# High and low part of the neighbour product made in the projection loop instead of in front of the edge sums

### What does this kernel compute?

```python
# N = 6250 nodes, D = 256, E = 106250 edges (src, dst), sorted by dst
xn  = layernorm(x)
agg = segment_sum(xn[dst], src, N)             # every edge adds a neighbour's row
mean = agg / maximum(segment_sum(1, src, N), 1)
gnn = xn @ W1.T + b1 + mean @ W2.T + b2        # the kernel sums y = xn @ W2.T instead of xn
x1  = x + gnn + linear_attention(xn)           # 8 heads, elu(q)+1, elu(k)+1
out = x1 + relu(expert_top1(layernorm(x1)))    # 32 experts, each row goes to one
```

### What was edited?

The split moves to where y still lies in PSUM, in the projection loop. ScalarE's one copy of y and z becomes two, and its copy of y rounds to the high part; VectorE gets one subtraction of 125 x 256 each turn for the low part. The table has rows of 512 numbers, low and high, and the gathers bring both. The passes over the gathered windows (52 on ScalarE, 39 on GpSimd, 13 on VectorE) are gone. Windows from number 25 on lie over buffers of the attention, so their gathers wait for its progress. The expert weights are loaded over the windows at other points of the last block.

```diff
-    y_table = nc.dram_tensor("y_table", [N, D], F32).ap()
+    y_table = nc.dram_tensor("y_table", [N, 2 * D], F32).ap()
...
-                act.copy(yz[:, par], ps[0:NB, 4 + par, :]).then_inc(a_y, 1)
+                act.copy(yt[:, par, D:2 * D], ps[0:NB, 4 + par, 0:D]).then_inc(a_hi, 1)
+                wait(act, v_base, s - 1)
+                act.copy(z[:, par], ps[0:NB, 4 + par, D:2 * D]).then_inc(a_y, 1)
...
+            def low(s, par):
+
+                v.wait_ge(a_hi, s + 1)
+                v.wait_ge(a_y, s + 1)
+                v.tensor_tensor(yt[:, par, 0:D], ps[0:NB, 4 + par, 0:D], yt[:, par, D:2 * D].bitcast(F32), ALU.subtract).then_inc(v_lo, 1)
...
-                          (AHEAD + 3, NS, xt_low), (0, NG, hot_block), (1, NG, sum_rank), (AHEAD + 4, NS, keys), (0, NG, count_own), (0, NG, values), (1, NG, hot_rank)],
+                          (AHEAD + 3, NS, xt_low), (0, NG, hot_block), (1, NG, sum_rank), (AHEAD + 4, NS, keys), (0, NG, count_own), (0, NG, values), (1, NG, hot_rank), (AHEAD + 4, NS, low)],
...
                 for g in range(NG):
+                    if g >= FREE:
+                        gp.wait_ge(v_qs, min(-(-((g + 1) * YW - NG * D) // (2 * D)), G))
                     window(g)
...
-                gp.wait_ge(v_qs, G)
-                gp.memset(y_hi[:, :, D:D + 2].bitcast(F32), 1.0).then_inc(p_one, 1)
-                for w in range(NG):
-                    if w % SHARE:
-                        gp.wait_ge(a_hi, w + 1)
-                        gp.tensor_tensor(y_lo[:, w, :], y_raw[:, w, :], y_hi[:, w, 0:D].bitcast(F32), ALU.subtract).then_inc(p_lo, 1)
...
-                        pe.matmul(ps[0:NB + 1, 2 + h, 0:D + 2], w, y_hi[:, g, :], start=(first and t == 0), stop=False)
-                        mm = pe.matmul(ps[0:NB + 1, 2 + h, 0:D], w, y_lo[:, g, :], start=False, stop=(last and t == 1))
+                        pe.matmul(ps[0:NB + 1, 2 + h, 0:D + 2], w, yy[:, g, D:YW], start=(first and t == 0), stop=False)
+                        mm = pe.matmul(ps[0:NB + 1, 2 + h, 0:D], w, yy[:, g, 0:D], start=False, stop=(last and t == 1))
...
-                        mine = (2 * q + 1) // SHARE + 1
-                        pe.wait_ge(v_lo, mine)
-                        pe.wait_ge(p_lo, 2 * q + 2 - mine)
+                        for k in range(2 * q // WL, (2 * q + 1) // WL + 1):
+                            pe.wait_ge(w_in[k], 16 * min(WL, NG - k * WL))
...
-                    for w in (2 * q, 2 * q + 1):
-                        if w % SHARE == 0:
-                            low(w)
```

More of the change, by code:

```diff
@@ L27 @@
 TWICE = NG * GE - E
-W1_AT = -(-NE * (D + 1) // D)
+YW = 2 * D + 2
+W1_AT = -(-NE * (D + 1) // YW)
+FREE = 25
 PG = 80
@@ L36 @@
 WL = 5
-LEAD = 5
-SHARE = 4
 BEHIND = 2736
@@ L186, in gps_layer @@
         hm0 = rt("hm0", [128, 128])
+        yt = rt("yt", [NB, 2, 2 * D], F32R)
         routing.close()
-        y_raw = routing.enter_context(nc.sbuf_tensor("y_raw", [128, NG, D], F32))[:]
+        yy = rt("yy", [128, NG, YW], F32R)
         routing.close()
-        y_lo = sb("y_lo", [128, NG, D], F32R)[:]
+        w2_sb = rt("w2_sb", [128, NE, D + 1])[0:H + 1]
+        w1_sb = rt("w1_sb", [128, 2, NE, H])
+        routing.close()
+        grow = rt("grow", [128, UN, YW])
+        routing.close()
+        sb("first_windows", [128, NG * D])
         phase = ExitStack()
@@ L210, in gps_layer @@
         qf_all = pb("qf_all", [NB, NS, D])
-        yz = pb("yz", [NB, 2, 2 * D])
+        z = pb("z", [NB, 2, D])
         wp_sb = pb("wp_sb", [128, 2, D])
@@ L227, in gps_layer @@
         phase.close()
-        y_hi = pb("y_hi", [128, NG, D + 2], F32R)
+        pb("last_windows", [128, NG * (D + 2)])
         cnt_T = [pb(f"cnt_T{k}", [128, 2, 2, 128], F32R) for k in range(2)]
@@ L236, in gps_layer @@
         phase.close()
-        flat = y_raw.rearrange("p g d -> p (g d)")
-        w2_sb = flat[0:H + 1, 0:NE * (D + 1)].rearrange("p (e d) -> p e d", d=D + 1)
-        w1_sb = flat[:, W1_AT * D:W1_AT * D + 2 * NE * H].rearrange("p (c e h) -> p c e h", c=2, h=H)
         xs = pb("xs", [128, XB, 2, XR])
@@ L288, in gps_layer @@
         ixb = pb("ixb", [128, 2, UN // 2], U32)
-        grow = pb("grow", [128, UN, D + 1])
         oneh = pb("oneh", [128, 2, PASS * NB])
@@ L331, in gps_layer @@
             "r_oh", "r_pre", "pe_rk", "r_prod", "r_r", "r_ohr", "v_val", "pe_rt", "a_rv", "r_ready"))
-        p_lo, a_hi, v_lo, v_o, pe_a, a_cn, pe_d, v_cm, v_cr, v_ev, x1_ready = (sem(n) for n in (
-            "p_lo", "a_hi", "v_lo", "v_o", "pe_a", "a_cn", "pe_d", "v_cm", "v_cr", "v_ev", "x1_ready"))
+        a_hi, v_lo, v_o, pe_a, a_cn, pe_d, v_cm, v_cr, v_ev, x1_ready = (sem(n) for n in (
+            "a_hi", "v_lo", "v_o", "pe_a", "a_cn", "pe_d", "v_cm", "v_cr", "v_ev", "x1_ready"))
         v_cols = sem("v_cols")
@@ L378, in store_y @@
             def store_y(s, par):
-                sp.wait_ge(a_y, s + 1)
-                sp.dma_start(y_v[:, bass.ds(s, 1), :], yz[:, par:par + 1, 0:D]).then_inc(y_out[par], 16)
+                sp.wait_ge(a_hi, s + 1)
+                sp.wait_ge(v_lo, s + 1)
+                sp.dma_start(y_v[:, bass.ds(s, 1), :], yt[:, par:par + 1, :].bitcast(F32)).then_inc(y_out[par], 16)
             run(sp, NS, [(0, store_y)])
@@ L396, in _ @@
             with sp.If(fast == 1):
-                sp.wait_ge(pe_d, NI * QP)
+                sp.wait_ge(pe_d, (NI - 1) * QP + (W1_AT * YW + 2 * NE * H) // (2 * YW) + 1)
             sp.dma_start(w1_sb, w1).then_inc(s_ew, 16)
@@ L460, in add_root @@
                 gp.wait_ge(a_xn, s + 1)
-                gp.tensor_tensor(x_sb[:, s, 0:D], x_sb[:, s, 0:D], yz[:, par, D:2 * D], ALU.add).then_inc(v_base, 1)
+                gp.tensor_tensor(x_sb[:, s, 0:D], x_sb[:, s, 0:D], z[:, par], ALU.add).then_inc(v_base, 1)
             def add_exponents(s, par):
@@ L488, in window @@
                 gp.sem_inc(alone_gp, 1)
-                gp.indirect_dma_start(y_raw[:, g, :], None, y_table,
+                gp.indirect_dma_start(yy[:, g, 0:2 * D], None, y_table,
                                       bass.IndirectOffsetOnAxis(ap=window_ix[:, g:g + 1], axis=0)).then_inc(w_in[g // WL], 16)
@@ L497, in _ @@
             with gp.If(fast == 1):
+                gp.memset(yy[:, 0:FREE, 2 * D:YW].bitcast(F32), 1.0).then_inc(p_one, 1)
                 for g in range(NG):
+                    if g >= FREE:
+                        gp.wait_ge(v_qs, min(-(-((g + 1) * YW - NG * D) // (2 * D)), G))
                     window(g)
+                gp.memset(yy[:, FREE:NG, 2 * D:YW].bitcast(F32), 1.0).then_inc(p_one, 1)
             def add_bias(g):
@@ L504, in add_bias @@
                 gp.tensor_tensor(pair, pair, bias[0:NB].rearrange("p (a d) -> p a d", a=1).to_broadcast([NB, 2, D]), ALU.add).then_inc(p_b, 1)
-            with gp.If(fast == 1):
-                gp.wait_ge(v_qs, G)
-                gp.memset(y_hi[:, :, D:D + 2].bitcast(F32), 1.0).then_inc(p_one, 1)
-                for w in range(NG):
-                    if w % SHARE:
-                        gp.wait_ge(a_hi, w + 1)
-                        gp.tensor_tensor(y_lo[:, w, :], y_raw[:, w, :], y_hi[:, w, 0:D].bitcast(F32), ALU.subtract).then_inc(p_lo, 1)
             gp.wait_ge(v_at, G)
@@ L530, in _ @@
                 gp.memset(dst2[:], 0).then_inc(s_c, 1)
-                gp.memset(grow[:], 1.0).then_inc(s_c, 1)
+                gp.memset(grow[:, :, 2 * D:YW], 1.0).then_inc(s_c, 1)
                 gp.iota(nodes[:], [[1, PASS], [NS, NB]], base=0, channel_multiplier=0,
@@ L550, in gather @@
                             gp.sem_inc(alone_gp, 1)
-                            gp.indirect_dma_start(grow[:, kk, 0:D], None, y_table,
+                            gp.indirect_dma_start(grow[:, kk, 0:2 * D], None, y_table,
                                                   bass.IndirectOffsetOnAxis(ap=ixb[:, hf, k:k + 1], axis=0)
@@ L682, in kv_act @@
                 act.wait_ge(pe_yz, s + 1)
-                wait(act, v_base, s - 1)
                 if isinstance(s, int):
@@ L707, in keep_turned @@
                 act.copy(qsT[:, par].rearrange("p c n -> p (c n)"), ps[:, 2 + par, 0:500]).then_inc(a_qt, 1)
[L709 to L713, removed]
             act.wait_ge(r_fit, 1)
             fast = act.value_load(fits[0:1, 0:1], min_val=0, max_val=1)
[L717 to L724, removed]
+            run(act, G, [(0, keep_turned)], peel=8)
             def counts(n, par):
@@ L739, in _ @@
                 for q in range(QP):
-                    for w in range(2 * (G - LEAD + q), min(2 * (G - LEAD + q) + 2, NG)):
-                        high(w)
                     counts(q, q % 2)
@@ L835, in kvyz @@
                 project(ps[0:NB, 0, 256:512], par, wq_h, wq_l).then_inc(pe_q, 1)
+                wait(pe, a_hi, s - 1)
                 wait(pe, a_y, s - 1)
+                wait(pe, v_lo, s - 1)
                 project(ps[0:NB, 4 + par, :], par, wyz_h, wyz_l).then_inc(pe_yz, 1)
@@ L950, in ready @@
```

(16 more changed lines are left out.)

### Where does the old version spend its time?

How to read it: one execution, slowest core, us unless ns; L and a number is a source line. 1 busy time by engine, 2 the same in 40 slices (tenths; PEclk the granted TensorE clock), 3 DMA queues, 4 the chain that set the end, 5 groups by cost and what they waited for, 6 DMA issues and landing times.

```text
span 1405.2 us, 34540 instructions
## 1 busy us (share of the span) xinstructions
PE 1304.9 (93%) x9990; PEld 1176.2 (84%) x9990; DVE 1140.2 (81%) x4228; ACT 688.8 (49%) x1533; POOL 476.6 (34%) x687
## 2 busy tenths in 40 slices
PE   1999999998987999999999999999999999985995
PEld 0888888887766999999999999999999999974773
DVE  5999999998999778777888888888877778863773
ACT  1566666664343444444444444444444444432773
POOL 4233333333786022222222222222222222222775
PEclk9999999999897999999999999999999999985997
DMA  9300000000328200000000000000000000043651
GB/s 221 59 22 22 20 20 22 22 22 23 102 90 232 73 9 8 7 7 7 7 7 8 7 7 7 7 7 13 10 7 7 7 7 7 8 128 100 192 174 39
DMA packets 61982, 61.46 MB, mean 44 GB/s; under 512 B 22626, under 2 KB 56378, under 8 KB 61749
## 3 DMA queue, kind: packets, MB, share of 16 engines
q1 hardware_dynamic: 41702, 39.47, 11.2%
q0 software_dynamic: 12736, 19.80, 4.7%
q10 hardware_dynamic: 7504, 1.74, 0.6%
HBM read 30.97 MB, written 34.04 MB: 46 GB/s over the span
## 4 chain that ended last, share of the span: by engine, by line
PE 85%; DVE 9%; issue 3%; DMA 1%; POOL 1%; DVEq 0%; ACT 0%; POOLq 0%; ACTq 0%
PE ps L910 22%; PE ps L911 22%; PE ps L823 12%; PE ps L900 10%; PE ps L806 6%; PE ps L1037 3%; PE ps L1046 3%; PE ps L1027 2%; PE ps L846 2%; DVE x_sb L1287 1%; DVE den L1215 1%; DVE oht L1257 1%; DMA dst_i<-in_dst 1%; DVE ohs L1258 1%; PE ps L816 1%
## 5 line engine op out<-in xcount | busy, mean ns | idle before, releaser
L910 PE MATMUL ps<-y_hi,cnt_T 128*126 128x258 f32 x2600 | 702.8, 303 | 16.3 <-DVE y_lo L1244 9.5
L911 PE MATMUL ps<-y_lo,cnt_T 128*126 128x256 f32 x2600 | 648.9, 282 | 0.0
L730 ACT CAST cnt_T<-ps 128x512 fp32r<-128x512 f32 x650 | 379.5, 588 | 442.4 <-PE ps L900 439.5
L910 PEld LDWEIGHTS ps<-y_hi,cnt_T 128*126 128x126 f32 x2600 | 489.9, 188 | 26.2 <-DVE y_lo L1244 9.8
L911 PEld LDWEIGHTS ps<-y_lo,cnt_T 128*126 128x126 f32 x2600 | 489.5, 188 | 0.0
L1258 DVE TENSOR_SCALAR ohs<-iota_b,cols 128x256 bf16<-128x256 bf16 x1300 | 386.5, 298 | 0.0
L1257 DVE TENSOR_SCALAR oht<-iota_b,cols 128x128 bf16<-128x128 bf16 x1300 | 340.3, 262 | 7.5 <-PE ps L900 1.7
L900 PE MATMUL ps<-ohs,oht 128*128 128x256 bf16 x1300 | 251.2, 278 | 4.2 <-DVE ohs L1258 4.2
L568 POOL TENSOR_SCALAR fve<-x_sb 125x1 f32<-125x1 f32 x50 | 13.9, 277 | 343.2 <-DVE x_sb L1302 343.2
L900 PEld LDWEIGHTS ps<-ohs,oht 128*128 128x128 bf16 x1300 | 79.8, 98 | 33.7 <-DVE ohs L1258 5.0
L1282 DVE TENSOR_SCALAR cm<-ps 125x2 f32<-125x2 f32 x25 | 4.0, 159 | 125.2 <-PE ps L911 125.2
(11 more groups left out here) (195 smaller groups left out, 2102.6 us busy)
## 6 DMA issues: line engine op xcount, KB each, us to landing
tokens_in<-nobody SPq DMA_DIRECT2D x2, 5200.0 KB, 31.3
xs<-tokens_in SPq DMA_DIRECT2D x40, 260.0 KB, 2.9
y_table<-yz SPq DMA_DIRECT2D x50, 125.0 KB
x_sb<-in_x SPq DMA_DIRECT2D x1, 4928.0 KB
y_raw<-in_w SPq DMA_DIRECT2D x1, 2088.1 KB
y_raw<-in_w SPq DMA_DIRECT2D x1, 2048.0 KB
out<-ys,xs POOLq DMA_INDIRECT x80, 2.5
y_raw<-y_table,window_ix POOLq DMA_INDIRECT x52, 2.7
```

The source lines that it names most:

```text
L730: act.copy(cnt_T[par][:].rearrange("p t h n -> p (t h n)"), ps[:, par, :]).then_inc(a_cn, 1)
L910: pe.matmul(ps[0:NB + 1, 2 + h, 0:D + 2], w, y_hi[:, g, :], start=(first and t == 0), stop=False)
L911: mm = pe.matmul(ps[0:NB + 1, 2 + h, 0:D], w, y_lo[:, g, :], start=False, stop=(last and t == 1))
```

### How fast was the old version?

| what | us |
|---|---|
| median of 3 runs (1401.56 to 1410.31) | 1404.48 |
| profiled execution, its time | 1407.03 |
| its span | 1405.2 |
| PE busy over the span | 1304.9 (93%) |
| DVE busy | 1140.2 (81%) |
| ACT busy | 688.8 (49%) |
| POOL busy | 476.6 (34%) |
| PE / DVE / ACT / POOL busy in 150 to 300 us (projection loop) | 149.92 / 145.28 / 93.66 / 60.20 |
| PE busy and granted clock in 418 to 424 us | 0.31, 0.96 |
| in 424 to 430 us | 2.19, 0.50 |
| in 430 to 440 us | 9.01, 0.81 |
| in 440 to 450 us | 6.75, 0.70 |
| DMA in 360 to 410 us (gathers) | about 100 GB/s, a third of the engines' time |
| DMA in 430 to 460 us | about 275 GB/s |

### Did it help?

The edit saved 0.95% of the run time.

The changed kernel takes 1389.53 us (median of 4 runs, 1387.54 to 1391.34) against 1403.49 us for the kernel before (median of 4). The ratio is 0.9905, with a 95% interval of 0.9884 to 0.9926: about 14 us less in the medians and 13 by the ratio, where the forecast was 7 (1397 against 1404.5).

A forecast was written before the change was run, and what follows sets the result against it. The prediction took VectorE to decide in both places, the first block and the projection loop. 1404.5 - 17 (first block) + 10 (projection loop) = 1397 us, with a range from 1386 to 1411 us.

The forecast's parts named there:

- the first block of the edge sums: Block 0: without the split it starts near 419 us with a warm TensorE and ends near 451 us, 17 us less.
- the term of the projection loop: Projection loop: the new subtraction makes VectorE the limit, about 0.2 us more a turn, 10 us over 50 turns.
- The turn of before: Projection loop before the change: 6.0 us a turn, with TensorE full and VectorE busy 5.8 us.
- VectorE's wait for ranks: Projection loop: VectorE waits 0.15 us a turn for ranks; in the slower case these waits remain or grow.
- The gathers of twice the bytes: First block: doubled gathers fit, having used a third of the DMA time; in the slower case they delay its windows.
- had room: Projection loop: ScalarE and the stores have room for the change; no size given.

### Why was the prediction wrong in its size?

**The main cause is the first block of the edge sums, and it was foreseen.** Before, the high and low parts were made from the gathered rows just in front of this block, mostly on GpSimd, and the block needed 50.7 us from its first counts to its finished sums; now it needs 31.9 us. That is 18.8 us less, where 17 were forecast. The first counts come 0.9 us later, so the sums are finished 17.9 us earlier; block and projection loop together were forecast to bring 7. Taking GpSimd's 39 subtractions alone out of the kernel before gave 1384.4 us against 1399.92 beside it, with the block complete at 449.9 us instead of 468.4.

**Most of that is GpSimd's grip on VectorE.** With all 52 subtractions on VectorE and none on GpSimd the block took 38.9 us, 11.8 less than before, though VectorE did four times as many of them; its one-hot builds took 0.24 us where, under GpSimd's pass, one took 1.33. The other 7.0 us, down to 31.9, came with taking VectorE's passes away as well: with all 52 of them VectorE needs 1.39 us for a pair of windows, and TensorE's pairs follow each other every 1.19 us where nothing holds them up. With 13 of them left and none on GpSimd the block took 33.1 us. TensorE's clock is a part of this and not a cause beside it: before, TensorE idled from 418 to 428 us, and its granted clock was 0.96 in 418 to 424 us and 0.50 in 424 to 430; over the block it was 0.83, and 1.00 in the changed kernel. TensorE's busy time for the same 263 matmuls fell from 36.96 to 31.35 us with it, so about 5.6 of the 18.8 us went by way of the clock.

**The step that failed is the term of the projection loop: 10 us forecast, under 2 measured.** The forecast put the new subtraction on top of VectorE's busy time, 5.8 + 0.33 us, and took VectorE as the limit of a turn of 6.15 to 6.25 us instead of 6.0. (The sum is 6.13, which would have made 6.5 us of the 10.) The turn went from 6.051 to 6.077 us, 0.026 us or 1.3 us in 49 turns; the last projection of the loop ended 1.5 us later, at 343.7 us. VectorE did become full, as forecast. What became of its sizes:

- The turn of before is 6.05 us. The forecast had 150 / 25 = 6.0, from a count of starts in a window that is known only to one instruction.
- VectorE's wait for ranks filled up, as counted: its idle time fell from 0.196 to 0.020 us a turn.
- The subtraction did not add its whole 0.33 us. VectorE's need rose from 5.86 to 6.06 us, by 0.20, and a second subtraction by another 0.19, with a turn 0.175 us longer. Beside it the other instructions together took 5.73 us of a turn instead of 5.86, and 5.59 beside two subtractions: the one-hot of blocks fell from 0.55 to 0.49 us, and to 0.35 with two, though the one-hot of ranks grew from 1.35 to 1.40 and 1.49. They were longer than they need be because GpSimd adds beside them: with GpSimd's two additions of a turn cut to 2 columns they took 5.22 us, VectorE's need fell by about 0.5 us, and TensorE set a turn of 6.006 us. So a part of VectorE's busy time was waiting for GpSimd, which the busy share shows as work: an estimate from these numbers is 0.64 us a turn before (5.86 - 5.22), 0.51 with the subtraction and 0.37 with two. That the added work gives GpSimd more time beside instructions that it doesn't hold up is the likely reason for the fall; no run shows it apart.

Leaving the new subtraction out of the changed kernel altogether left a turn of 6.098 us: the loop pays nothing for it that can be told apart from how the instructions happen to fall.

The Trainium skill, SBUF — State Buffer, section "SBUF: two separate sides", says that VectorE and GpSimd share one pair of ports, that it is an exclusive lock and not a split of bandwidth, and that a VectorE instruction is in this contention in its two-port modes, or with two SBUF inputs against a GpSimd instruction that reads SBUF. By that rule, this case's traces agree: with GpSimd's additions cut, the one-hot of ranks went from 1.40 to 1.22 us and the values from 0.81 to 0.55, and the keys, which read PSUM, stayed at 0.41.

**What was right.** The gathers of twice the bytes delayed nothing that shows: the first sums waited 0.55 us, for a copy of counts, and TensorE was busy for 31.35 of the block's 31.90 us. They took more of the DMA engines than a doubling, though, 0.82 of their time in 360 to 410 us instead of 0.33. ScalarE was busy for 94.2 of 150 us in the loop, as before (93.7), and so had room.

**What stays open.** The later blocks take 32.82 us where they took 32.73, 2.1 us in 24 blocks, spread over all of them; the reason isn't known. Nor is it known why the turn is 6.098 us without the new subtraction, 0.05 us more than in the kernel before. The stretch after the last block is 147.5 us in the changed kernel's profiled execution and 151.3 in that of the kernel before. It isn't counted as a gain: the changed kernel without its subtraction, which has the same code there, took 151.3 us too. What differs is TensorE's clock: from 36 to 56 us after the last block's sums it was granted 0.82 in the kernel before and 0.81 in the one without the subtraction, but 1.00 in the changed kernel. The rest of the profiled spans adds up: 17.9 us less at the end of block 0 (the loop's cost is in it), 2.1 us given back in the later blocks, 3.8 us after them, together 19.6. Without that last stretch it is 15.8, near the measured 13 to 14 us.

### What carries over to other kernels?

VectorE's busy time beside a busy GpSimd can be partly waiting, as it was here. Before adding to it, look for the same instruction at two lengths in the trace, and take the shorter as its work; an added instruction may then cost less than its length, and taking a pass off GpSimd can pay even where VectorE has to do it instead. Splitting or rounding where the value is made, in a stage whose engines have gaps, beats doing it in front of the stage that waits for it. A kernel with work left out can lose elsewhere what it saves, by a tenth of a us in how two engines' instructions fall; compare stage by stage before a total is believed.

### What did the runs show of the hardware?

- Under GpSimd's subtractions of 0.62 us and more VectorE's bf16 one-hot builds of 0.24 us took 0.64 to 1.33 us, and one 2.23; one GpSimd addition of 1.35 us made a 0.28 us build take 1.40.
- Whether that last collision happened went with starts 0.12 us apart, and with 0.5 us a block, 11 to 12 us over the kernel: two kernels with less work took 33.2 to 33.3 us a block instead of 32.7 to 32.8.
- A VectorE that was idle for 0.02 us of a 6.08 us turn still took a further instruction of 0.33 us for 0.175 us a turn.
